# A two-layer masked attention kernel on 8 cores: f16 halves for the last x group, x loaded first, and a new order on every engine

## The edit

Group 7 of x becomes "split": its values are f16 high and low halves (`split_x` on ScalarE, `low_x` on VectorE), its keys are turned from those halves, and its two layer 0 steps (10 and 15) have f16 products and a `low` on VectorE. The loads of x groups 1 and 2 go ahead of those of y; W comes late. On ScalarE the copies of the first keys go ahead of y group 0, which goes ahead of the own queries. GpSimd computes `rstd_x(0)` ahead of `inv_x(0)`. On VectorE `make_q0` now stands ahead of `centre_x(1)`, but behind `stats_x` of groups 1 and 2. All the other beats are moved too. No function changes. A number is a beat, and None means that the call isn't made on that engine.

```diff
-SPLIT = ()
+SPLIT = (7,)
 TENSOR_AT
-    scores=[3, 5, 8, 9, 10, 12, 15, 18, 21, 26, 27, 29, 30, 34, 36, 39, 45, 48, 49, 50, 51, 55, 56, 58, 59, 62,
-        63, 67, 68, 70, 72, 74],
-    turn_keys=[0, 4, 6, 7, 13, 14, 22, 24],
-    spread_rows=[1],
-    turn_q0=[2],
+    scores=[3, 6, 7, 9, 10, 14, 17, 18, 24, 25, 27, 28, 30, 31, 35, 37, 47, 48, 49, 50, 53, 55, 56, 58, 59, 61,
+        64, 66, 67, 69, 71, 73],
+    turn_keys=[0, 4, 5, 8, 11, 16, 20, 23],
+    spread_rows=[2],
+    turn_q0=[1],
...
 SCALAR_AT
-    split_x=[None, None, None, None, None, None, None, None],
-    copy_keys=[3, 10, 12, 17, 22, 25, 33, 35],
-    copy_q0=[5],
-    split_q0=[6],
-    split_y=[0, 4, 20, 38, 49, 57, 65, 78],
-    square_y=[1, 2, 7, 8, 62, 73, 74, 80],
+    split_x=[None, None, None, None, None, None, None, 34],
+    copy_keys=[0, 10, 11, 17, 21, 27, 32, 37],
+    copy_q0=[3],
+    split_q0=[4],
+    split_y=[2, 5, 7, 30, 61, 62, 63, 64],
+    square_y=[1, 6, 8, 24, 59, 72, 79, 80],
...
 VECTOR_AT
-    low=[None x 16, 102,
-        103, 106, 109, 110, 114, 115, 116, 119, 123, 124, 127, 128, 131, 133, 134],
-    stats_x=[0, 4, 8, 9, 11, 21, 23, 34],
-    var_x=[2, 7, 10, 12, 15, 26, 27, 37],
-    centre_x=[1, 5, None, None, None, None, None, None],
-    low_keys=[None, None, 25, 33, 39, 42, 53, 54],
-    low_x=[None, None, None, None, None, None, None, None],
-    make_q0=[6],
-    low_yT=[60, 64, 65, 68, 84, 85, 86, 90],
-    low_y=[61, 62, 69, 74, 87, 88, 91, 118],
+    low=[None x 10, 68, None x 4, 85, 103, 106,
+        110, 113, 114, 115, 118, 121, 122, 124, 125, 128, 129, 132, 133, 135],
+    stats_x=[0, 4, 5, 10, 14, 17, 23, 37],
+    var_x=[1, 6, 8, 12, 21, 22, 35, 40],
+    centre_x=[2, 9, None, None, None, None, None, None],
+    low_keys=[None, None, 27, 36, 38, 49, 52, None],
+    low_x=[None, None, None, None, None, None, None, 50],
+    make_q0=[7],
+    low_yT=[64, 65, 69, 70, 74, 75, 87, 89],
+    low_y=[57, 60, 61, 62, 88, 90, 93, 96],
...
 POOL_AT
-    rstd_x=[1, 2, 3, 4, 7, 8, 9, 10],
-    inv_x=[0, 5, 6, 11, 12, 13, 14, 15],
+    rstd_x=[0, 2, 3, 4, 6, 7, 10, 12],
+    inv_x=[1, 5, 8, 9, 11, 13, 15, 16],
...
 DMA_AT
-    load_x=[None, 3, 4, 5, 6, 7, 10, 11],
-    load_adj=[12, 13, 18, 19, 20, 21, 22, 23],
-    load_w=[2],
-    load_y=[0, 1, 8, 9, 24, 26, 27, 28],
-    load_yT=[14, 15, 16, 17, 25, 29, 30, 31],
+    load_x=[None, 0, 1, 3, 4, 6, 8, 14],
+    load_adj=[11, 13, 17, 18, 19, 20, 21, 22],
+    load_w=[26],
+    load_y=[2, 5, 7, 15, 23, 24, 28, 30],
+    load_yT=[9, 10, 12, 16, 25, 27, 29, 31],
```

More of the change, by code:

```diff
@@ L38 @@
 TENSOR_AT = dict(
-    scores=[3, 5, 8, 9, 10, 12, 15, 18, 21, 26, 27, 29, 30, 34, 36, 39, 45, 48, 49, 50, 51, 55, 56, 58, 59, 62,
-        63, 67, 68, 70, 72, 74],
-    turn_keys=[0, 4, 6, 7, 13, 14, 22, 24],
-    spread_rows=[1],
-    turn_q0=[2],
[L44 to L48, removed]
+    scores=[3, 6, 7, 9, 10, 14, 17, 18, 24, 25, 27, 28, 30, 31, 35, 37, 47, 48, 49, 50, 53, 55, 56, 58, 59, 61,
[3 more added lines that the diff above has]
+    turn_q0=[1],
+    turn_att=[36, 45],
+    project=[38, 46],
+    turn_q1=[44, 52],
+    products=[12, 13, 15, 19, 21, 22, 26, 29, 32, 33, 34, 39, 40, 41, 42, 43, 51, 54, 57, 60, 62, 63, 65, 68,
+        70, 72, 74, 75, 76, 77, 78, 79],
     keep_warm=[None, None, None, None],
@@ L52 @@
 SCALAR_AT = dict(
-    weights=[9, 11, 14, 16, 18, 24, 28, 29, 37, 40, 41, 44, 45, 51, 52, 55, 67, 68, 69, 70, 71, 75, 76, 77, 79,
-        81, 82, 83, 84, 85, 86, 87],
-    exps=[13, 15, 19, 21, 26, 27, 30, 31, 39, 42, 43, 46, 47, 53, 54, 56, None, None, None, None, None, None,
+    weights=[9, 13, 14, 19, 20, 25, 28, 33, 38, 39, 43, 44, 46, 51, 55, 56, 69, 70, 71, 74, 75, 76, 77, 78, 81,
+        82, 83, 84, 85, 86, 87, 88],
+    exps=[12, 15, 16, 22, 26, 29, 35, 36, 40, 41, 45, 47, 49, 53, 57, 58, None, None, None, None, None, None,
@@ L56 @@
         None, None, None, None, None, None, None, None, None, None],
     rectify_x=[None, None, None, None, None, None, None, None],
-    split_x=[None, None, None, None, None, None, None, None],
+    split_x=[None, None, None, None, None, None, None, 34],
     square_x=[None, None, None, None, None, None, None, None],
-    copy_keys=[3, 10, 12, 17, 22, 25, 33, 35],
-    copy_q0=[5],
-    split_q0=[6],
-    split_yT=[23, 32, 34, 36, 59, 60, 61, 63],
-    split_y=[0, 4, 20, 38, 49, 57, 65, 78],
@@ L65 @@
-    square_y=[1, 2, 7, 8, 62, 73, 74, 80],
[L66 to L69, removed]
+    copy_keys=[0, 10, 11, 17, 21, 27, 32, 37],
+    copy_q0=[3],
+    split_q0=[4],
+    split_yT=[18, 23, 31, 42, 48, 50, 60, 65],
+    split_y=[2, 5, 7, 30, 61, 62, 63, 64],
+    square_y=[1, 6, 8, 24, 59, 72, 79, 80],
+    copy_att=[52, 66],
+    copy_att_T=[54, 68],
+    split_q1=[67, 73],
+    store=[89, 90],
 )
 VECTOR_AT = dict(
-    mask=[29, 35, 36, 41, 44, 46, 50, 57, 58, 63, 66, 67, 71, 79, 81, 82, 99, 100, 104, 107, 108, 111, 112, 113,
-        117, 120, 121, 125, 126, 129, 130, 132],
@@ L75 @@
-    low=[None, None, None, None, None, None, None, None, None, None, None, None, None, None, None, None, 102,
-        103, 106, 109, 110, 114, 115, 116, 119, 123, 124, 127, 128, 131, 133, 134],
-    stats_x=[0, 4, 8, 9, 11, 21, 23, 34],
-    var_x=[2, 7, 10, 12, 15, 26, 27, 37],
-    shift_x=[None, None, None, None, None, None, None, None],
-    centre_x=[1, 5, None, None, None, None, None, None],
-    norm_x=[None, None, 18, 19, 31, 32, 47, 48],
-    square_x=[3, 13, 22, 38, 40, 49, 51, 55],
@@ L83 @@
-    ones_x=[17, 30, None, None, None, None, None, None],
-    low_keys=[None, None, 25, 33, 39, 42, 53, 54],
-    low_x=[None, None, None, None, None, None, None, None],
-    scale_x=[16, 20, 28, 43, 45, 52, 56, 59],
-    take_rows=[14],
-    make_q0=[6],
-    low_q0=[24],
-    square_y=[None, None, None, None, None, None, None, None],
-    low_yT=[60, 64, 65, 68, 84, 85, 86, 90],
-    low_y=[61, 62, 69, 74, 87, 88, 91, 118],
[L93 to L104, removed]
+    mask=[28, 29, 34, 41, 46, 47, 54, 58, 63, 66, 67, 71, 72, 76, 83, 84, 102, 105, 108, 109, 111, 112, 116,
+        117, 119, 120, 123, 126, 127, 130, 131, 134],
+    low=[None, None, None, None, None, None, None, None, None, None, 68, None, None, None, None, 85, 103, 106,
+        110, 113, 114, 115, 118, 121, 122, 124, 125, 128, 129, 132, 133, 135],
@@ new lines @@
+    stats_x=[0, 4, 5, 10, 14, 17, 23, 37],
+    var_x=[1, 6, 8, 12, 21, 22, 35, 40],
+    shift_x=[None, None, None, None, None, None, None, None],
+    centre_x=[2, 9, None, None, None, None, None, None],
+    norm_x=[None, None, 15, 24, 25, 33, 44, 48],
+    square_x=[3, 11, 26, 30, 39, 43, 51, 56],
+    ones_x=[19, 32, None, None, None, None, None, None],
+    low_keys=[None, None, 27, 36, 38, 49, 52, None],
+    low_x=[None, None, None, None, None, None, None, 50],
+    scale_x=[16, 18, 31, 42, 45, 53, 55, 59],
@@ L105 @@
+    take_rows=[13],
+    make_q0=[7],
+    low_q0=[20],
+    square_y=[None, None, None, None, None, None, None, None],
+    low_yT=[64, 65, 69, 70, 74, 75, 87, 89],
+    low_y=[57, 60, 61, 62, 88, 90, 93, 96],
+    sum_1=[73, 92],
+    residual=[77, 94],
+    stats_1=[78, 95],
+    var_1=[80, 98],
+    centre_1=[79, 97],
+    square_1=[81, 100],
+    max_1=[82, 101],
+    make_q1=[86, 104],
+    low_q1=[91, 107],
+    half_1=[99, 136],
+    base_1=[137, 138],
+    finish=[139, 140],
 )
 POOL_AT = dict(
-    rstd_x=[1, 2, 3, 4, 7, 8, 9, 10],
@@ L109 @@
-    inv_x=[0, 5, 6, 11, 12, 13, 14, 15],
-    inv_y=[16, 17, 20, 21, 22, 24, 25, 26],
+    rstd_x=[0, 2, 3, 4, 6, 7, 10, 12],
+    inv_x=[1, 5, 8, 9, 11, 13, 15, 16],
+    inv_y=[14, 17, 18, 19, 22, 25, 26, 27],
     low=[None, None, None, None, None, None, None, None, None, None, None, None, None, None, None, None, None,
         None, None, None, None, None, None, None, None, None, None, None, None, None, None, None],
-    len_1=[18, 23],
-    rstd_1=[19, 27],
+    len_1=[20, 23],
+    rstd_1=[21, 24],
```

## The program it belongs to

```python
# x: 4096x128, adj: 4096x4096 of 0/1, W: 128x128, y: 4096x128, all float32
h = maximum(layernorm(x), 0)
n = norm(h, axis=-1)                                # layer 0
A = exp(tanh((h @ h.T / (n n.T)) * b / 8) * 8) * adj
x = x + (A / A.sum(-1)) @ h @ W.T + bias
h = maximum(layernorm(x), 0)                        # layer 1
P = softmax(l2norm(h) @ l2norm(y).T + (1 - adj) * -1e10)
x = x + 0.5 * (P @ y) + 0.5 * h
```

## Baseline

| | |
|---|---|
| median of 3 runs | 126.85 us (126.57 to 126.94) |
| profiled execution | 127.36 us |
| its span, slowest core | 125.8 us (the cores: 124.3 to 125.8) |
| busy: PE / DVE / ACT / POOL | 106.5 / 105.1 / 88.6 / 46.2 us |
| granted TensorE clock | 0.992 to 1.000 of full speed on every core |
| chain that ended last | PE 78%, DMA 5%, DVE 4%, issue 4%, ACT 3% |

### One profiled run, no edit

One profiled execution on the slowest core, in us unless ns is written; L12 is line 12 of the kernel. 1 busy time (PEld: TensorE's weight loads), 2 busy tenths in 40 slices (PEclk: granted clock), 3 DMA queues, 4 the chain that ended last, 5 costly groups with the idle time before them and its releaser, 6 DMA issues.

```text
span 125.8 us, 3301 instructions; the slowest of 8 cores (124.3 to 125.8 us)
## 1 busy us (share of the span) xinstructions
PE 106.5 (85%) x998; PEld 89.2 (71%) x998; DVE 105.1 (84%) x260; ACT 88.6 (70%) x218; POOL 46.2 (37%) x50
## 2 busy tenths in 40 slices
PE   0140799989999999999999998699999999998760
PEld 0120455367999998899899987489989876668660
DVE  0618999799999999695687996999999994999970
ACT  2780666999979879998899976889968628444000
POOL 4060833730640277710008981503900995000000
PEclk9999999999999999999999999999999999999998
DMA  2899999999999950270209400000000000000002
GB/s 52 204 244 247 309 247 300 272 358 318 339 310 318 310 214 0 26 232 3 83 3 183 156 0 0 0 0 5 3 5 0 0 5 0 5 3 0 0 0 89
DMA packets 7893, 15.22 MB, mean 121 GB/s; under 512 B 579, under 2 KB 4804, under 8 KB 6852
## 3 DMA queue, kind: packets, MB, share of 16 engines
q1 hardware_dynamic: 7440, 14.62, 39.8%
q10 hardware_dynamic: 436, 0.39, 0.9%
HBM read 14.75 MB, written 0.26 MB: 119 GB/s over the span
## 4 chain that ended last, share of the span: by engine, by line
PE 78%; DMA 5%; DVE 4%; issue 4%; ACT 3%; SPq 1%; DVEq 0%; ACTq 0%
PE O L436 23%; PE S L409 10%; PE S L411 9%; PE S L410 9%; PE S L399 7%; DMA rows<-x_keys 5%; PE O L441 5%; PE O L445 5%; PE O L443 4%; PE T L336 3%; ACT wts L552 2%; DVE wts_lo L762 1%; DVE wts L756 1%; PE T L366 1%; PE T L349 1%
## 5 line engine op out<-in xcount | busy, mean ns | idle before, releaser
L552 ACT ACTIVATE wts<-S,key_scale 128x256 f32<-128x256 f32 (+1 forms) x104 | 46.3, 539 | 14.5 <-PE S L411 9.7
L756 DVE TENSOR_TENSOR wts<-adj,wts 128x1024 f32<-128x1024 f32 x28 | 33.4, 1217 | 2.5 <-ACT wts L559 2.4
L436 PE MATMUL O<-rows,wts 128*128 128x129 f32 x256 | 30.3, 275 | 0.0
L436 PEld LDWEIGHTS O<-rows,wts 128*128 128x128 f32 x256 | 29.4, 191 | 0.4 <-issue 0.2
L409 PE MATMUL S<-q_T,keys 128*128 128x256 f16 (+1 forms) x96 | 27.8, 290 | 1.8 <-ACT wts L552 1.1
L930 POOL TENSOR_TENSOR roots<-moments,neg_half 128x4 f32<-128x4 f32 x16 | 19.0, 1199 | 28.2 <-DVE squares_x L672 17.1
L411 PE MATMUL S<-q_T,keys 128*128 128x256 f16 (+1 forms) x96 | 27.9, 290 | 0.0
L410 PE MATMUL S<-q_T,keys 128*128 128x256 f16 (+1 forms) x96 | 27.8, 290 | 0.0
L441 PE MATMUL O<-vals,wts 128*128 128x129 f16 x128 | 22.4, 221 | 1.3 <-DVE wts_lo L762 1.2
L445 PE MATMUL O<-vals,wts_lo 128*128 128x129 f16 x128 | 22.4, 219 | 0.0
L443 PE MATMUL O<-vals,wts 128*128 128x128 f16 x128 | 22.4, 218 | 0.0
(11 more groups left out here) (75 smaller groups left out, 131.0 us busy)
## 6 DMA issues: line engine op xcount, KB each, us to landing
adj<-adjT SPq DMA_DIRECT2D x8, 1024.0 KB, 19.7
y_rows<-y_keys SPq DMA_DIRECT2D x8, 256.0 KB, 3.8
y_T<-yT SPq DMA_DIRECT2D x8, 256.0 KB, 9.0
rows<-x_keys SPq DMA_DIRECT2D x7, 256.0 KB, 6.9
out<-x_res ACTq DMA_DIRECT2D x2, 128.0 KB, 2.5
x_res<-x_own SPq DMA_DIRECT2D x1, 128.0 KB, 2.8
x_res<-x_own ACTq DMA_DIRECT2D x1, 128.0 KB, 3.0
w_T<-WT SPq DMA_DIRECT2D x1, 64.0 KB, 5.4
```

The costliest lines, as they stand in the source:

```text
L436: last = nc.tensor.matmul(o, wts[i % SLOTS][:, c], rows[:, t0 + j, 0:D + 1], start=first and j == 0 and u % HALF == 0, stop=final and j == ...
L552: last = nc.scalar.activation(e[:, c], S[i % 2][:, c], ACT.Exp if layer else ACT.Tanh, scale=key_scale[layer][:, t0 + j:t0 + j + 1])
L756: nc.vector.tensor_tensor(tiles(wts[i % SLOTS]), a, tiles(e), ALU.mult).then_inc(wts_ready, 1)
```

## On the chip

New time over old: 0.9669, so faster.

The changed kernel takes 122.78 us (median of 4 runs, 122.70 to 122.90) against 126.89 us for the kernel before in the same comparison: ratio 0.9669, 95% interval 0.9626 to 0.9711, or 4.1 us less. The profiled execution has a span of 121.2 us on its slowest core (119.9 to 121.2 over the cores), where the kernel before had 125.8.

What follows compares the result with a forecast made beforehand. The prediction took TensorE to bound the kernel from about 14 us on. Sum: 126.85 - 2.3 (start) - 0.8 (shorter group 7 products) + 0.4 (two more `low` operations) = 124.1 us, range 122.3 to 126.2 us.

Steps and rivals of the forecast that it cites:

- the earlier own queries: At the start, TensorE idles 4.6 us until q0 is made; loading x groups 1 and 2 first wins 2.3 us (1.5 to 3.3).
- The charge for y group 0: At the start, ScalarE squares and copies the later-loaded y group 0 ahead of copying q0, taking back up to 1 us.
- The f16 halves: In group 7's two layer 0 steps, f16 products take 1.37 instead of 1.79 us, saving 0.8 us of TensorE.
- The worry: Before layer 1, two more `low` operations (2.4 us) on VectorE, with slack nearly gone, ahead of their products: 0.4 us charged.
- The rest of the new order I count as neutral: All other moved operations, beyond the start and group 7's halves, were counted as changing the time by nothing.
- The forecast's other side: VectorE, nearly full from 10 to 50 us, makes TensorE wait; start gives only 1 us: 127.4 us; chance of slower 0.08.

## Review

### Why the prediction was right, and where its steps missed

The forecast was 124.1 us with a range of 122.3 to 126.2. The measured 122.78 us lies inside, with a gain of 4.1 us where 2.75 was forecast.

**The main causes: the earlier own queries, and about as much again from the order behind them.** The forecast said that TensorE starts late because q0, the own queries, is late, that VectorE stands 2.9 us for x group 1 ahead of making it, and that loading x first and passing the rest wins 2.3 us. That was right in kind. With only the new start put into the old kernel, the first scores began at 11.51 instead of 13.93 us (medians over the cores), VectorE ended at 119.92 instead of 122.33 us, and the kernel took 125.27 us against 127.19: 1.9 us less (1.3 to 2.4). With the rest of the new order added, group 7 still in float32, it took 123.42 us, another 1.85 us less. The f16 halves on top brought 122.78 us, 0.6 us less. These three add up to 4.4 us across two comparisons, where the direct one gives 4.1.

**Loads and order needed each other.** The new loads alone made the kernel slower (ratio 1.0063): TensorE had turned q0 by 10.69 us and then stood 4.0 us, since ScalarE had its work on y groups 0 and 1 ahead of the copy. The new order with the old loads began its scores at 13.44 us and took 125.19 us, 2.4 us more than the changed kernel.

**The charge for y group 0 was wrong.** The forecast counted up to 1 us lost because ScalarE squares and splits y group 0 ahead of copying q0. In the changed kernel ScalarE was through at 10.65 us and waited another 0.25 us for TensorE, so it cost nothing. What limited the start was VectorE, which did the statistics of x group 2 (from 7.98 us) ahead of q0 (8.71 us). The margin is thin: by this trace, with q0 more than 0.25 us earlier, y group 0 would hold the copy.

**The f16 halves: net size near, reasoning half right.** The forecast was 0.8 us of products saved, less 0.4 us for two `low` operations on a nearly full VectorE. The product step measured 1.38 us against 1.79, as forecast. Taking the halves out of the changed kernel costs 0.6 us (123.42 against 122.78 us; VectorE's end 119.29 against 118.66 us), close to the whole saving, so the charge was nearly nil. The worry was sound for the old order: there, with the new start, TensorE waited 1.8 us for VectorE where it had not before and VectorE's end did not move (120.05 against 119.92 us); the timed 124.63 against 125.27 us hints at some gain, but the intervals of the two overlap and the trace puts it behind VectorE's end, in the stores.

**"The rest of the new order I count as neutral" is the step that failed.** The forecast put this term at nothing and gave no reason. It measured 1.85 us: the new start in the old order took 125.27 us, and the new order without the halves, with the same first scores (11.51 us in both), took 123.42 us. It has two parts.

The first is 0.6 us at VectorE's end (119.92 and 119.29 us, medians). Of it 0.2 us is there when the last product of layer 0 ends (70.97 and 70.78 us) and 0.4 us comes later. TensorE's listed waits behind the start fall from 3.4 to 2.9 us on the slowest cores. The obvious candidate, the 1.2 us of waits for the last `low` operations, is not it alone: with the layer 1 order added to the new start, these waits went and VectorE still ended at 120.23 us; a 0.8 us wait for att had come instead of most of them. On the slowest cores, which set the time, VectorE's end moves by more, 1.1 us (120.83 and 119.74 us). Which moves make this part stays open.

The second is behind VectorE's end. On the slowest cores the time from there to the end of the span is 3.0 us with the new start alone and 2.2 us with the whole order. The traces show what goes with it: one packet of the queue that the profile calls instruction, 0.9 to 1.6 us long. Over the cores of the eight kernels profiled, from VectorE's end to the end of the span took 2.6 to 3.4 us in all 18 cores in which that packet was under way together with the stores' packets, and 2.1 to 2.3 us in the 46 others. In the new order, with the halves or without, that packet is over before the stores begin, on every core. No run moves the packet by itself. Nothing in the forecast foresaw this part: it is luck, and nothing here says that another order or kernel would have it.

**The sum.** On the slowest cores the span falls from 125.8 to 121.2 us: 3.8 us to VectorE's end (122.87 and 119.08 us) and 0.8 us behind it. In medians over the cores VectorE ends 3.7 us earlier: 2.4 with the start, 0.6 with the rest of the order, 0.6 with the halves. The forecast came 1.3 us above the measured time. Its start was 0.4 us too large by the timed gain, its halves 0.2 us too small and its zero for the rest 1.85 us too small, so that the time fell inside the range by the range's width and not by what the forecast knew.

**The forecast's other side did not come.** It was that a full VectorE turns TensorE's lead into waits, at 127.4 us. The old order with the new start alone shows no new waits; with the halves added to it, 1.8 us of such waits came, and the time was still 124.63 us.

### What to carry to other kernels

When a stream of work that is bound by one engine starts late, the start is worth about its length, here 2.4 us in the trace and 1.9 us in the time, of 127, but only if every engine's order lets the first operands pass: an early load behind an old queue made the kernel slower. Look at each engine on the way (load, statistics, turn, copy) and ask what stands ahead of the critical operation there and when its own data lands. Cheaper matmuls that need an extra operation elsewhere pay only where that operation is placed early enough; the same halves moved VectorE's end by 0.6 us in one order and not at all in another. And time an order as a whole before calling it neutral: here it was worth as much as the start, in part through the stores at the very end, which no engine's busy time shows.

### What the runs showed that I had not expected

The first scores step takes 3.4 to 3.75 us for 4 instructions on every core of every kernel here, and the next one 1.94 us on the slowest core of the kernel before, for the same work in shape and count, although the granted clock of those stretches reads 1.00. On that core TensorE had been busy for 2.9 us of the 9.2 us ahead of the first step. Since it took 3.75 us wherever it lay (14.69 us or 11.64 us), it did not take from the gain. No run tests its cause. The Trainium skill, in "TensorE: Matmul & The Clock Gate", section "What's actually happening", says that an idle array runs at 1.2 GHz and is let up to 2.4 GHz once it is busy; by that rule the first step would run at half speed, and the ratio of 3.75 to 1.94 agrees with it while the granted-clock figure does not show it.

Chain of the kernel before, first two float32 scores steps (start us, us, what):

```profile
14.27 3.75 PE S L399 x4
...
18.88 1.94 PE S L399 x4
```

The time from VectorE's last operation to the end of the span also moved without any change to the stores: 2.2 to 3.3 us over the cores of the kernel before, and 2.1 to 2.3 us in the changed one. The DMA queues during the stores, on a core of the kernel before with 3.3 us (core 7, 121.9 to 124.5 us), then on one with 2.2 us (core 3, 122.6 to 124.2 us):

```profile
q10 hardware_dynamic: 288, 0.26, 29.8%
q8 instruction: 1, 0.02, 2.2%
...
q10 hardware_dynamic: 288, 0.26, 46.9%
```

The `q10` packets are the stores. The instruction packet, of 16 KB, lasts 0.9 us from 122.44 us on the first core, amid the stores (121.96 to 124.42 us); on the second it is over at 121.91 us, and the stores begin at 122.67. In the changed kernel it begins 3.6 to 3.9 us ahead of the stores on every core. Over the eight kernels, 18 of the 64 cores have the packet and the stores at one time: six of the kernel before, seven with the new loads alone, five with the new start alone. Those are the 18 with 2.6 to 3.4 us; all the others have 2.1 to 2.3 us. Since no run moves that packet alone, this is a coincidence in time without an exception, and not a test. In the profiled execution with the layer 1 order, core 3 has such a packet at 124.5 us, behind its span of 122.7 us, and this is one of the executions that end 2.4 us above the slowest core's span.
